# Routing of batches 0 to 2 placed inside the last batch's stick-breaking steps, and a row of expert tiles

**Trace summary.** How to read it: one execution, slowest core, us unless ns; L and a number is a source line. 1 busy time by engine, 2 the same in 40 slices (tenths; PEclk the granted TensorE clock), 3 DMA queues, 4 the chain that set the end, 5 groups by cost and what they waited for, 6 DMA issues and landing times.

```text
span 1758.3 us, 26924 instructions
## 1 busy us (share of the span) xinstructions
PE 1542.2 (88%) x9156; PEld 962.5 (55%) x9157; DVE 932.1 (53%) x2545; ACT 849.3 (48%) x2043; POOL 417.4 (24%) x287
## 2 busy tenths in 40 slices
PE   3799999874199999569999798899999999999997
PEld 2456565644055555335666555556565656565664
DVE  2467777772011111146656768666666666666642
ACT  1377777651022222125666565555555555555632
POOL 4210221212500000160000134424151515252300
PEclk9899999995599999879999999999999999999998
DMA  5300000008211112125000010000000000000000
GB/s 99 120 1 2 1 1 1 1 2 308 87 36 48 36 48 84 39 81 176 13 13 1 12 49 4 4 4 4 4 4 4 16 4 4 16 16 16 28 12 19
DMA packets 43355, 62.32 MB, mean 35 GB/s; under 512 B 5407, under 2 KB 34533, under 8 KB 43237
## 3 DMA queue, kind: packets, MB, share of 16 engines
q1 hardware_dynamic: 37956, 45.05, 7.6%
q0 software_dynamic: 5280, 15.73, 3.3%
HBM read 39.81 MB, written 18.87 MB: 33 GB/s over the span
## 4 chain that ended last, share of the span: by engine, by line
PE 41%; DVE 9%; issue 4%; ACT 3%; POOL 1%; DMA 0%; ACTq 0%; DVEq 0%; POOLq 0%
PE pair L1956 9%; PE pair L1924 6%; PE pair L1871 5%; PE pair L1840 5%; PE pair L1851 4%; PE pair L1939 3%; PE pair L1891 3%; PE pair L1964 3%; DVE local_prob L1460 2%; DVE xn L1518 2%; ACT local_prob L1634 1%; PE pair L1933 1%; PE pair L1897 1%; DVE sb_w L1477 1%; DVE local_prob L1439 1%
## 5 line engine op out<-in xcount | busy, mean ns | idle before, releaser
L482 DVE TENSOR_TENSOR_SCAN sb_prod<-big,scan_floor 128x128 f32<-128x128 f32 (+3 forms) x256 | 202.4, 855 | 84.8 <-PE pair L620 59.3
L1643 ACT ACTIVATE local_probT<-pair 128x512 f32<-128x512 f32 x192 | 111.4, 593 | 207.7 <-PE pair L1851 206.6
L1634 ACT ACTIVATE local_prob<-local_prob,local_neg_max 128x256 f32<-128x256 f32 (+3 forms) x384 | 190.3, 500 | 22.5 <-DVE local_neg_max L1439 22.2
L1347 POOL TENSOR_TENSOR local_rnorm<-local_norm_sq,half 128x16 f32<-128x16 f32 x32 | 93.2, 2912 | 380.8 <-DVE local_norm_sq L1491 380.8
L1956 PE MATMUL pair<-local_probT,big 128*128 128x512 f32 (+1 forms) x352 | 159.6, 604 | 3.2 <-ACT local_probT L1721 3.2
L1025 PE MATMUL pair<-big,moe_x_inT 128*128 x320 | 151.3, 601 | 7.3 <-ACT moe_x_inT L965 7.3
L935 DVE TENSOR_TENSOR moe_hidden<-pair,moe_act_gate 128x512 f32<-128x512 f32 x40 | 27.7, 692 | 198.4 <-PE pair L1025 198.4
L1851 PEld LDWEIGHTS pair<-ident,local_prob 128*128 128x128 f32 x768 | 86.2, 141 | 69.3 <-issue 53.3
L1851 PE MATMUL pair<-ident,local_prob 128*128 128x128 f32 x768 | 118.3, 281 | 4.4 <-DVE local_prob L1455 2.5
L1460 DVE TENSOR_TENSOR local_prob<-local_prob,local_inv 128x512 f32<-128x512 f32 (+1 forms) x128 | 119.0, 930 | 4.4
L554 ACT ACTIVATE sb_prodT<-pair 128x512 f32<-128x512 f32 x160 | 89.0, 599 | 55.4 <-PE pair L620 55.3
(11 more groups left out here) (228 smaller groups left out, 2765.0 us busy)
## 6 DMA issues: line engine op xcount, KB each, us to landing
big<-w SPq DMA_DIRECT2D x8, 1024.0 KB, 13.9
moe_in<-sb_zero SPq DMA_DIRECT2D x1, 5120.0 KB, 16.5
moe_x_in<-moe_in SPq DMA_DIRECT2D x10, 512.0 KB, 3.8
moe_out<-moe_y_out POOLq DMA_DIRECT2D x10, 512.0 KB, 3.3
big<-w SPq DMA_DIRECT2D x8, 512.0 KB, 12.2
big<-wqkv SPq DMA_DIRECT2D x2, 1536.0 KB, 6.2
big<-w SPq DMA_DIRECT2D x4, 640.0 KB
moe_in<-h SPq DMA_DIRECT2D x4, 512.0 KB, 2.9
```

Source lines behind the costliest of these rows:

```text
L482: dve.tensor_tensor_scan(prod[s % 2][:, qd, 0:w][:, ::-1], keep[s % 2][:, qd, 0:w][:, ::-1], scan_floor[:, N - w:N][:, ::-1], 0.0, ALU.mul ...
L1634: last = act.activation(own, own, ACT.Exp, bias=neg_max[:, a % 2, hd:hd + 1], scale=-1.0, accum_out=sums[:, a % 2, hd:hd + 1])
L1643: act.activation(probT[:, k, :], RING[SLOT["t", no] % 3], ACT.Copy).then_inc(turned_sb, 1)
```

**Timings so far.**

| what | us |
|---|---|
| median of 3 runs (lowest, highest) | 1757.9 (1757.11, 1759.74) |
| the profiled execution, its time | 1759.89 |
| the profiled execution, its span | 1758.3 |
| TensorE busy | 1542.2 (88%) |
| VectorE busy | 932.1 (53%) |
| ScalarE busy | 849.3 (48%) |
| GpSimd busy | 417.4 (24%) |

**Task.**

```python
h = h + sb_attention(layernorm(h))          # 4 batches x 512 tokens, 16 heads of 16
x = layernorm(h)                            # 2048 x 256
logits = x @ router                         # 8 experts
top2, idx = top_k(logits, 2)
weight = softmax(top2)
# the rows of x sorted by expert, each group of rows times its own expert's weights
gate, up = split(x_sorted @ w13[expert])    # 256 -> 2 x 512
y = (silu(gate) * up) @ w2[expert]          # 512 -> 256
h = h + sum over a token's two experts of weight * y
```

**Modification.**

- The choice of experts and the places of the rows are computed one batch at a time. Those of batches 0 to 2 stand inside the steps of the fourth batch's attention: two transposes into the bank `ps_x`, logits, `choose`, `count`, `place` and `scatter` at fixed steps. Those of the fourth batch come after its normalization.
- Every expert has a region of 16 tiles in DRAM of its own, so that a row's slot needs only the counts of the batches so far. `xs` and `ys` grow from 40 to 135 tiles of 128 rows x 1 KB, and both are cleared (before, `xs` alone was).
- A table, made at the end, lists which 39 tiles are run (`tile_at`) and with which expert (`tile_e`). The loop on the chip over 10 x 4 tiles becomes 39 tiles written out one after the other, with one load and one store for each tile in a ring of 4.
- The experts' weights are loaded in the attention's block: all of `w2` and expert 0 of `w13` at the start of the fourth batch, the rest after its last projection.
- In all 64 steps of attention the four groups of transposes of a step, which followed one another, are spread between the step's other matmuls, and ScalarE's copies are put between its sigmoids.

```diff
-MOE_TILES = (2 * B * N + MOE_E * (P - 1)) // P
-MOE_STEP = 4
-MOE_TILES = -(-MOE_TILES // MOE_STEP) * MOE_STEP
+MOE_ROW = (2 * B * N + MOE_E * (P - 1)) // P
+MOE_REGION = NT
+MOE_TILES = MOE_E * MOE_REGION + MOE_ROW - 2 * NT
+MOE_RING = 4
...
+        TURN_AT = [(0, 1), (5, 6), (9, 12)]
+        LOGITS_AT, COUNT_AT = [2, 8, 13], [4, 10, 16]
+        CHOOSE_AT, PLACE_AT, SCATTER_AT = [2, 8, 13], [4, 10, 16], [6, 11, 19]
...
-                sp.dma_start(xs.rearrange("(j p) n -> p j n", p=P),
-                             zero.unsqueeze(1).to_broadcast([P, MOE_TILES, D])).then_inc(xs_cleared, 16)
-                sp.wait_ge(xs_cleared, 16)
+                sp.dma_start(router_w[:, :, :], router.rearrange("(c p) n -> p c n", p=P)).then_inc(loaded_router, 16)
+                for rows in (xs, ys):
+                    sp.dma_start(rows.rearrange("(j p) n -> p j n", p=P),
+                                 zero.unsqueeze(1).to_broadcast([P, MOE_TILES, D])).then_inc(cleared, 16)
+                sp.wait_ge(cleared, 32)
+                sp.wait_ge(oT_done, (B - 1) * T)
+                sp.wait_ge(pv, (B - 1) * S)
+                sp.wait_ge(piece_ps, piece_no(B - 1, "u1"))
+                for e in range(MOE_E):
+                    sp.dma_start(W2[:, e], w2[e].rearrange("(c p) n -> p c n", p=P)).then_inc(loaded_w, 16)
+                sp.dma_start(W13[:, 0], w13[0].rearrange("(c p) n -> p c n", p=P)).then_inc(loaded_w, 16)
+                sp.wait_ge(out_ps, NT)
+                for e in range(1, MOE_E):
+                    sp.dma_start(W13[:, e], w13[e].rearrange("(c p) n -> p c n", p=P)).then_inc(loaded_w, 16)
...
+                def scatter(b):
+                    pool.wait_ge(cleared, 32)
+                    pool.wait_ge(xn_done, (b + 1) * T)
+                    pool.wait_ge(route, b * R_ALL + R_SLOT)
+                    for t in range(b * T, (b + 1) * T):
+                        for k in range(2):
+                            pool.indirect_dma_start(xs, bass.IndirectOffsetOnAxis(ap=slot[:, k, t:t + 1], axis=0),
+                                                    xn_all[:, t, :], None).then_inc(scattered, 16)
...
+                    for rb, at in enumerate(SCATTER_AT):
+                        if s == (B - 1) * S + at:
+                            scatter(rb)
+                scatter(B - 1)
...
+                def choose(b):
+
+                    base = b * R_ALL
+                    dve.wait_ge(routed, b + 1)
+                    for t in range(T):
+                        dve.max(best[:, t, :], ps_x[:, t * MOE_E:(t + 1) * MOE_E]).then_inc(route, 1)
+                    dve.wait_ge(route, base + R_BEST)
+                    dve.tensor_sub(gap[:, b * T:(b + 1) * T], best[:, :, 1], best[:, :, 0]).then_inc(route, 1)
+                    for t in range(T):
+                        dve.max_index(best_at[:, t, :], best[:, t, :],
+                                      ps_x[:, t * MOE_E:(t + 1) * MOE_E]).then_inc(route, 1)
+                    dve.wait_ge(route, base + R_INDEX)
+                    dve.tensor_copy(best_f[:, :, :], best_at[:, :, :]).then_inc(route, 1)
+                    dve.wait_ge(route, base + R_FLOAT)
+                    for k in range(2):
+                        dve.tensor_tensor(chosen[k][:, :, :],
+                                          numbers[:, 0:MOE_E].unsqueeze(2).to_broadcast([P, MOE_E, T]),
+                                          best_f[:, :, k].unsqueeze(1).to_broadcast([P, MOE_E, T]),
+                                          ALU.is_equal).then_inc(route, 1)
...
+                def place(b):
+
+                    base = b * R_ALL
+                    dve.wait_ge(counted, b + 1)
+                    dve.tensor_copy(total[:, :, :].rearrange("p e t -> p (e t)"),
+                                    ps_x[:, MOE_E * T:2 * MOE_E * T]).then_inc(route, 1)
+                    dve.wait_ge(route, base + R_TOTAL)
+                    dve.tensor_tensor_scan(upto[:, :, :].rearrange("p e t -> p (e t)"),
...
+                    dve.tensor_copy(slot[:, :, b * T:(b + 1) * T], slot_f[:, :, :]).then_inc(route, 1)
+                    dve.tensor_tensor(start[:], start[:], upto[:, :, T - 1], ALU.add).then_inc(route, 1)
+                    dve.wait_ge(route, base + R_ALL)
...
+                    for rb in range(B - 1):
+                        if s == (B - 1) * S + CHOOSE_AT[rb]:
+                            choose(rb)
+                        if s == (B - 1) * S + PLACE_AT[rb]:
+                            place(rb)
...
+                choose(last)
+                place(last)
+                tables()
...
+                    sigmoid(s + 1, 0)
+                    copy_t(s - 1, 0)
+                    sigmoid(s + 1, 1)
...
+                    turn(s - 1, 0)
...
+                    for rb in range(B - 1):
+                        for n in range(C):
+                            if s == (B - 1) * S + TURN_AT[rb][n]:
+                                free_x(s)
+                                turn_r(rb, n, ps_x)
+                        if s == (B - 1) * S + LOGITS_AT[rb]:
+                            free_x(s)
+                            router_logits(rb)
+                        if s == (B - 1) * S + COUNT_AT[rb]:
+                            free_x(s)
+                            count(rb)
+                    turn(s - 1, 1)
+                    turn(s - 1, 2)
                     if 2 <= s < STEPS + 2:
                         weigh(s - 2)
-                    if 1 <= s < STEPS + 1:
-                        turn(s - 1)
...
+                    turn(s - 1, 3)
+                last = B - 1
+                pe.wait_ge(kept, 2 * STEPS)
+                for n in range(C):
+                    turn_r(last, n, ps_l[n])
+                pe.wait_ge(h_done, NT)
+                router_logits(last)
+                count(last)
...
-                with sp.Fori(0, STEPS) as j:
-                    sp.wait_ge(x_ps.sem, x_ps.at(j, 0))
-                    sp.dma_start(x_in[:, :, :], xs_tiles[:, bass.ds(K * j, K), :]).then_inc(x_loaded.sem, 16)
...
+                for j in range(MOE_ROW):
+                    if j >= K:
+                        sp.wait_ge(x_ps, j - K + 1)
+                    place = sp.value_load(tile_at[0:1, j:j + 1], min_val=0, max_val=MOE_TILES - 1)
+                    sp.dma_start(x_in[:, j % K, :].unsqueeze(1), xs_tiles[:, bass.ds(place, 1), :]).then_inc(x_loaded[j % K], 16)
...
+                for j in range(MOE_ROW):
+                    pool.wait_ge(y_done, j + 1)
+                    place = pool.value_load(tile_at[0:1, j:j + 1], min_val=0, max_val=MOE_TILES - 1)
+                    pool.dma_start(ys_tiles[:, bass.ds(place, 1), :], y_out[:, j % K, :].unsqueeze(1)).then_inc(stored[j % K], 16)
...
+                turn_in(0)
+                last_expert, expert = None, expert_of(0)
+                for j in range(MOE_ROW):
+                    pe.wait_ge(x_done, j + 1)
+                    if j >= 2:
+                        pe.wait_ge(gated, j - 1)
+                    widen(j, expert, 0, ps_gate, gate_ps)
+                    if j + 1 < MOE_ROW:
+                        turn_in(j + 1)
+                    if j >= 1:
+                        turn_hidden(j - 1)
+                        pe.wait_ge(hid, j)
+                    widen(j, expert, 1, ps_up, up_ps)
+                    if j >= 1:
+                        narrow(j - 1, last_expert)
+                    last_expert = expert
+                    if j + 1 < MOE_ROW:
+                        expert = expert_of(j + 1)
+                turn_hidden(MOE_ROW - 1)
+                narrow(MOE_ROW - 1, last_expert)
```

More of the change, by code:

```diff
@@ L351, in sem, with own @@
             return ctx.enter_context(nc.semaphore(f"sb_{name}"))
-        wqk = st("wqk", [P, 2 * C, D])
[L354 to L359, removed]
+        def own(name, shape, dt=F32):
+            return ctx.enter_context(nc.sbuf_tensor(f"moe_{name}", shape, dt))
+        q, kT, u, v_add, v_mul = [[], []], [], [], [], []
+        for k in range(2):
+            for p in range(2):
+                q[p].append(st(f"q{p}{k}", [P, QG, N]))
+            kT.append(st(f"kT{k}", [P, QG, N]))
+            u.append(st(f"u{k}", [P, T, SB_H * SB_PAD]))
+            v_add.append(st(f"v_add{k}", [P, G, N]))
+            v_mul.append(st(f"v_mul{k}", [P, G, N]))
+            if k == 0:
+                dxT = st("dxT", [P, C, N])
+        wqk = st("wqk", [P, 2 * C, D])
         keep = [st(f"keep{k}", [P, 4, N]) for k in range(2)]
@@ L533, in _, with sigmoid, copy_t @@
                                       rstd[:, t:t + 1], ALU.subtract, ALU.mult).then_inc(xn_done, 1)
+                choose(last)
+                place(last)
+                tables()
             @block.scalar
             def _(act):
-                def sigmoid(s):
+                def sigmoid(s, pair):
+                    if s >= STEPS:
+                        return
                     w = (s % S // QUADS + 1) * P
```

(149 more changed lines are left out.)

423 lines of the change are left out of this document (161 added, 262 removed).

**Estimate beforehand.** The prediction took a serial hand-over to bound the kernel between attention and experts, and TensorE in the experts. Its sum was 1757.9 - 47 (hand-over) - 21 (tiles) - 2 (last store) + 8 (routing) = 1696 us, range 1680 to 1720.

**Outcome.** The kernel now needs 4.5% less time.

The changed kernel takes 1679.3 us (median of 4 runs, 1677.94 to 1681.38) against 1757.6 us for the kernel before (4 runs, 1757.11 to 1759.74): a ratio of 0.9553, 95% interval 0.9537 to 0.9570, faster by 78 us. The forecast was 1696 us with a range of 1680 to 1720, so the direction was right and the size just outside. The profiled execution has a span of 1679.4 us (1758.3 before).

The account below looks back on a forecast made before the run.

Parts of the forecast that it names:

- The forecast for the hand-over: Fourth batch's normalizing multiply to first expert tile: 34 us left of 80.8, so 47 us less.
- The 17: On the hand-over path: one batch's transposes, logits, choice and places would stay, estimated at 17 us.
- The weights: Between attention and experts: the remaining expert weights should land beneath the shortened path; no time of their own.
- the row of tiles: In the experts: 39 tiles in one row take 235 us instead of 256.2, so 21 us less.
- reading a tile's expert into a register of TensorE: In the experts: register reads of 1 us before each of 39 tiles' matmuls, counted only in the slower case.
- The spread transposes: In attention's steps: the new order of transposes was counted as nothing, either sign being possible.
- The 8 us: Fourth batch of attention: three times some 5 us of small VectorE operations added, partly hidden, charged as 8 us.
- The strongest rival: Attention and experts: 118 us added against 70 saved, 1806 us; slower by over 0.2% had chance 0.03.
- forecast as 2: At the experts' end: a last store of one tile instead of four gives perhaps 2 us less.

**Why the prediction was right in direction and wrong in size.**

**The main cause of the 78 us is the shorter hand-over between attention and experts, 50.9 us of it.** From the fourth batch's normalizing multiply to the first expert tile the kernel took 80.8 us before and 29.8 us after. Two things left this path. The first is 24 of 32 scatters, which GpSimd issues one after the other every 1.26 us: with all 32 put back behind the last slots, and nothing else changed, the kernel took 1709.1 us instead of 1679.3, and this stretch took 60.1 us. The second is the routing of three batches: from the multiply to the first scatter that waits for the last slots 34.8 us became 13.9 us. No run puts the routing alone back, so this part is read from the traces (80.8 - 60.1 = 20.7 us, or 34.8 - 13.9 = 20.9); it holds a wait of 1.1 us for the router's weights too, which are now loaded early. The forecast for the hand-over had 17 us of routing, 10.2 of scatters and 6.6 of landing, 34 us, where 13.9, 8.9 and 7.1 were measured. The 17 was 3 us too much, and eight scatters have only seven distances of 1.27 us between them. The weights, now loaded around this stretch, did not hold it: the last scatter to the first tile took 7.1 us, whether they landed until shortly before (DMA share 0.96 from 400 to 410 us, 0.21 from 410 to 420) or long before.

**The second part is the row of tiles, 22.8 us, as forecast (21).** Two tiles follow each other in 5.82 us before and after. Draining the changed kernel's row after every fourth tile, as the loop had to, made it 18.5 us slower (1697.8 us). In the profiled executions the drains are 16.8 us of the 22.8, and the fortieth tile, 5.82 us, is nearly all of the rest. The fear that reading a tile's expert into a register of TensorE could stop it 39 times did not come true: in 460 to 640 us TensorE was busy 180.0 of 180 us.

**The step that failed is "The spread transposes I count as nothing, as either sign is possible".** Every step of attention now issues its groups of transposes (up to four) between its other matmuls, and ScalarE its copies between its sigmoids, and this was worth 13.5 us. The new order alone, put into the kernel before, took it from 1758.5 to 1745.0 us (ratio 0.9926, 0.9910 to 0.9943); taken out of the changed kernel it cost 13.8 us (1693.1 us). With that term in place of zero the forecast of 1696 us would have been 1682.5 us, against 1679.3 measured; the other terms missed by a few us each, in both directions.

The page of the kernel before had signs of it. Below are VectorE's scans and TensorE's transposes, before and then after the whole change (busy, mean ns; idle before):

```profile
L482 DVE TENSOR_TENSOR_SCAN sb_prod<-big,scan_floor 128x128 f32<-128x128 f32 (+3 forms) x256 | 202.4, 855 | 84.8 <-PE pair L620 59.3
L620 PE MATMUL pair<-ident,sb_prod 128*128 128x128 f32 x640 | 92.5, 283 | 13.2 <-ACT sb_prodT L554 11.0
```

```profile
L635 DVE TENSOR_TENSOR_SCAN sb_prod<-big,scan_floor 128x128 f32<-128x128 f32 (+3 forms) x256 | 208.5, 879 | 39.6 <-ACT big L711 23.3
L810 PE MATMUL pair<-ident,sb_prod 128*128 128x128 f32 x640 | 97.5, 283 | 5.8 <-DVE sb_prod L635 4.0
```

TensorE looked full in attention (48.6 of 50 us in the window from 250 to 300 us), so I took the order of its work as neutral. But a step's transposes come in groups of four through two banks of PSUM, each of which must be copied out by ScalarE before it is reused. Issued one after the other, the later groups wait for these copies; issued between other matmuls, the copies run under those. The waits went with the order in all four kernels:

| kernel | scans waited for transposes | transposes waited for ScalarE's copies |
|---|---|---|
| before | 59.3 us | 11.0 us |
| before, with the new order | 18.6 us | 4.2 us |
| changed | 15.7 us | 1.5 us |
| changed, with the old order | 57.5 us | 10.9 us |

The scans' waits shrank by over 40 us and the kernel by 13.5, so most of these waits had cost nothing. Nor is the idle time of TensorE the whole gain. These are the stretches from 88 us to the end of the third batch, before and after (busy of PE, PEld, DVE, ACT, POOL; clock, DMA share, GB/s):

```profile
88.00:323.00 235.00, 223.83 (x2115) 137.54 (x2114) 168.36 (x240) 170.75 (x390) 37.20 (x24) 0.99 0.01 1
```

```profile
88.00:305.30 217.30, 211.00 (x2124) 137.66 (x2126) 175.26 (x241) 168.24 (x391) 43.16 (x24) 1.00 0.37 123
```

Of 17.7 us TensorE's idle time gave 4.9, and 12.8 came out of the time that the profile counts as busy, at nearly the same number of matmuls. A batch takes 70.7 us instead of 75.4. That the order does this is shown by the two runs; how the 12.8 us divide between hidden waits and matmuls that overlap better is not. Busy share alone did not show that there was time to win.

**The 8 us charged for routing inside the fourth batch were near the 8 to 11 measured, but partly by luck.** The forecast took them for small operations on a full VectorE. VectorE was indeed busy 10.00 of 10 us in late steps of that batch before, and the new order of transposes wins nothing there (63.2 us with it, 63.4 without). The routing cost 8.0 us with the transposes together and 11.0 us with them spread. But much of the 11 is a wait of TensorE that was not foreseen: the third count of rows per expert waited 2.7 us for an addition behind VectorE's last scans, and TensorE's granted clock went from 1.00 (2.4 GHz) to 0.50 (1.2 GHz) behind that wait. With the count one step later the last row block took 15.7 us instead of 21.8 us in the profiled executions, which leaves 68.1 - 63.2 = 4.9 us for the routing, while the median fell only from 1679.3 to 1676.3 us, with intervals that overlap; so the size of this term is not settled.

**The strongest rival did not occur.** It came to 1806 us and let each of the 64 steps lose 1 us by the earlier transposes, VectorE's routing cost 15 us, and each tile's register read 1 us. The reads cost nothing visible, the routing cost 8 to 11 us, and the order was a gain, since the scans were mostly done when TensorE came to their transposes: these waited 4.0 us for scans over the whole kernel, 2.2 us before. Their weight loads, which overlap other matmuls, waited 23.1 us against 15.6.

The 1.4 us between the last store and the first gather, forecast as 2, came with a store of 128 KB instead of 512 KB. Such a store lands after 2.0 us by the profile's page, 3.3 before. The Trainium skill, "DMA: Bandwidth & Descriptors", in "Anatomy of one DMA", fits 2.0 us plus the bytes over 436 GB/s for GpSimd's DMAs; an estimate by that page is 2.3 and 3.2 us, and the traces agree within 0.3 us.

**What to carry to other kernels.**

Work that needs only part of the data (one batch's routing) can move under an earlier stage when its result is made addressable without the totals, here by a region for each expert; then only the last part's share stays on the serial path. Before calling an order of work on a nearly full engine neutral, look at what ended its partners' idle time: where a scan waits for the last of several transposes, and the transposes for copies out of their banks, spreading the groups between independent matmuls is worth trying. The waits do not say how much it will give, and here it gave nothing in the batch where VectorE had no waits left. When small work is moved into another stage's steps, check what shared bank or in-order queue it must wait behind in that stage's last steps, where little other work is left.

**What the runs showed of the hardware.**

GpSimd issues an indirect DMA of 128 rows every 1.26 us when alone (0.96 us and 0.30 us between). Beside VectorE's scans single ones took up to 1.93 us, but the scans did not get slower: in the fourth batch 16 of 384 columns took 15.1 us with scatters in the steps and 15.0 us with all scatters behind them.

Clearing two buffers of 17 MB kept the DMA engines at a share of 0.98 to 1.05 from 60 to 150 us. TensorE was busy 49.67 of 50 us in the second part of it (100 to 150 us), and attention did not suffer: the second and third row blocks took 16.9 and 20.0 us beside this traffic, and the same in the kernel before with only the order of transposes changed, which has a DMA share near 0 there.

The first step of attention began 1.2 us earlier in the kernel before with only the order of later steps changed (91.15 us against 92.31). No run here explains that.
